# Attention's query and key slots kept over two layers, cleared by GpSimd, the first four batches loaded by the projection's sync program

## The chip, the cores and the metric

One Trainium2 chip, of which one core runs the kernel. The metric is the device time of one execution in microseconds (us): the median of the runs shown, and beside it one execution taken by the hardware profiler, whose span the views below divide up.

## What is computed

The reference passes x, 32 sequences of 256 tokens of 128 values in float32, through four layers, each a mixing part and a feed-forward part. Two parts are multi-head attention with 16 heads of 8 values, and they alone are touched here: the mixing part of the third layer (causal), and the first half of the fourth layer's feed-forward part (all keys, with biases). Cut to what matters:

```python
# third layer, x: (32, 256, 128)
Q, K, V = heads(x @ W_dq @ W_uq), heads(x @ W_dkv @ W_uk), heads(x @ W_dkv @ W_uv)
scores = where(causal, einsum('bqhd,bkhd->bhqk', Q, K) / sqrt(8), -inf)
out = einsum('bhqk,bkhd->bqhd', softmax(scores), V).reshape(B, S, 128) @ W_o
# fourth layer, inside its feed-forward part
q, k, v = split(x @ in_proj_w.T + in_proj_b, 3)
o = einsum('bhqk,bhkd->bhqd', softmax(q k^T / sqrt(8)), v)
x = x_normalised + o @ out_proj_w.T + out_proj_b
```

## The kernel before

The kernel is written engine by engine: each stage is a block in which every engine has its own program, and at the end of a block all engines wait for each other. Within a block semaphores order the work. "Layer 2" and "layer 3" below are the tags of the two attentions in the code (counting from 0): projection `p2` and attention `h2`, projection `p3` and attention `h3`.

**The projection** (`project`, L1929) runs over 16 units of 512 tokens with three buffers each. VectorE sets three value buffers to one (L1951) and then, for each unit, normalises four tiles (L391, in a helper: x less its mean, times the inverse deviation, both one value per partition). TensorE turns the tiles (L400) and multiplies by the query, key and value weights (L2006, L2011). Queries and keys are split into three bf16 parts each: ScalarE writes the first (L2028), VectorE subtracts it (L1962), ScalarE writes the second (L2036), VectorE subtracts again (L1972). The order on VectorE is unit n's normalisation, unit n-2's second subtraction, unit n-1's first; so eight normalising instructions (two units) come ahead of the first subtraction. SyncE (`store`, L2044) issues per unit six stores to `q_stack` and `k_stack` in device memory (L2050, L2051) and one of the values to `v_ones` (L2055), and at the end waits for the last stores (L2061 to L2063). In layer 2 GpSimd has nothing to do in this block; in layer 3 it adds a bias row to the normalised tiles (L1991) and writes them to `x2`.

**Attention** (`attend`, L2070) runs over 32 batches of one sequence, in four slots. A slot is a pair of tiles `sq` and `sk` (128 rows x 16 heads x 256 tokens, bf16), of which 48 rows are loaded, three more hold the maxima's parts (queries) or ones (keys), and the rest must be zero, and a tile `vb` for the values. When the block begins, VectorE clears one row tile `zrow` and the four `sq` and four `sk` (L2166 to L2169, each linked to the next by a semaphore), and the sums' bank `ps_o` (L2170), and casts the causal mask (L2173). SyncE loads the mask (L2132), waits until the tiles are clear (L2133), copies the rows of ones to the four `sk` (L2135), and loads four batches, four DMAs for each (`load`, L2137): queries (L2140), keys (L2142), zeros for the three rows (L2144), values (L2145). Only then does it go into its loop, where a later batch is loaded as soon as its slot is free.

TensorE waits for the clearing (L2241) and the ones (L2242), and at a batch's first head for its four loads (L2247). Then it is two batches ahead with the scores from which only the maxima are taken (L2252, for VectorE's L2181 to L2184); the maxima go through device memory into the three rows (L2156, L2158); the second scores (L2267) go through ScalarE's exponential (L2353, L2356), and the values are weighed with them (`weigh`, L2274, L2282).

What sets the order of the first loads:

```python
sp.wait_ge(chained, k_zero)                      # L2133: all eight slot tiles are clear
for u in range(SLOTS):
    sp.dma_start(sk[u][KR:KM, :, :], ones_rows).then_inc(ones_in[n_att], 16)
...
for b in range(SLOTS):                           # L2160
    load(b, b)
run(sp, step)
```

Of the kernel before, what the change touches and what calls it, by code (L numbers as in the profile page):

```python
# [17 lines left out]
ds = bass.ds  # L18

P = 128  # L20
# [152 lines left out]
def build(nc, x_in, pack_in, maskb_in, w0_in, w1_in, w3_in, out, ktab, ychan, q_stack, k_stack, ones_rows, v_ones,  # L173
          m_parts, xs1, xs3, ys):
    ctx = ExitStack()
    with ctx:
        pool = Semaphores(nc, ctx, 48)

        def sem(name):
            return ctx.enter_context(nc.semaphore(name))  # L180
# [27 lines left out]
        ones_in = [sem(f"ones_in{n}") for n in range(2)]  # L208
# [76 lines left out]
        for t, nf, choices in (("e1", F1 // P, 2), ("e3", F3 // P, 1)):  # L285
# [28 lines left out]
            loaded=[SlotSignal(pool, f"{t}_loaded{u}", 64, u, 4) for u in range(4)]) for t in ("h2", "h3")}  # L314
# [1614 lines left out]
        def project(tag, src, w, keep=None):  # L1929
# [4 lines left out]
            with ExitStack() as st:  # L1934
# [10 lines left out]
                with pool.loop_block(NU) as block:  # L1945
# [3 lines left out]
                    def _(dve):  # L1949
# [34 lines left out]
                        staggered(dve, NU, S, (0, normed), (2, split_on), (1, split))  # L1984

# [82 lines left out]
        SLOTS = 4  # L2068

        def attend(tag, causal, dst, w):  # L2070
# [10 lines left out]
            n_att = list(attns).index(tag)  # L2081
            scale = HD ** -0.5
            VW = HD + 1

            def at(name, b, k):

                return s[name].now(b, k)

            with ExitStack() as st:
                sq = [sb(f"{tag}_sq{u}", [P, NH, SEQ], BF16, stack=st) for u in range(SLOTS)]  # L2090
                sk = [sb(f"{tag}_sk{u}", [P, NH, SEQ], BF16, stack=st) for u in range(SLOTS)]
                zrow = sb(f"{tag}_zrow", [KM - KR, NH, SEQ], BF16, stack=st)
# [10 lines left out]
                if causal:  # L2103
                    msk = sb(f"{tag}_msk", [P, 3 * P], stack=st)
                    mskb = sb(f"{tag}_mskb", [P, 3 * P], BF16, stack=st)
# [19 lines left out]
                with pool.loop_block(NB) as block:  # L2125
                    k_zero = n_chain[0] + 2 * SLOTS + 1
                    k_set = k_zero + (2 if causal else 1)

                    @block.sync
                    def _(sp):  # L2130
                        if causal:
                            sp.dma_start(msk[:, :], maskb_in).then_inc(loaded, 16)  # L2132
                        sp.wait_ge(chained, k_zero)  # L2133
                        for u in range(SLOTS):
                            sp.dma_start(sk[u][KR:KM, :, :], ones_rows).then_inc(ones_in[n_att], 16)  # L2135

                        def load(b, u):  # L2137
                            cols = ds(b * SEQ, SEQ)
                            up = s["loaded"][u].sem
# [20 lines left out]
                        for b in range(SLOTS):  # L2160
                            load(b, b)
# [3 lines left out]
                    def _(dve):  # L2165
                        link(dve, dve.memset(zrow[:, :, :], 0.0))  # L2166
                        for u in range(SLOTS):
                            link(dve, dve.memset(sq[u][:, :, :], 0.0))
                            link(dve, dve.memset(sk[u][:, :, :], 0.0))  # L2169
                        link(dve, dve.memset(ps_o[:, :, :], 0.0))  # L2170
                        if causal:
                            dve.wait_ge(loaded, 32)
                            link(dve, dve.tensor_copy(mskb[:, :], msk[:, :]))  # L2173
# [66 lines left out]
                    def _(pe):  # L2240
                        pe.wait_ge(chained, k_set)  # L2241
                        pe.wait_ge(ones_in[n_att], 16 * SLOTS)  # L2242
# [148 lines left out]
        stats(x_res)  # L2391
        with ExitStack() as st2:
# [26 lines left out]
            project("p2", x_res, dict(qk=(w_qkv[:, 0, :], w_qkv[:, 1, :]), b=(None, None), v=w_qkv[:, 2, :], bv=None))  # L2419
        attend("h2", True, x_res, dict(o=c("wo2")))  # L2420
# [223 lines left out]
        with ExitStack() as st3:  # L2644
            x2 = sb("x2", [P, NT, D], stack=st3)
            project("p3", x_res, dict(qk=(c("wq3"), c("wk3")), b=(c("bq3"), c("bk3")), v=c("wv3"),
                                      bv=every_row("bv3")), keep=(x2, every_row("bo3")))
            attend("h3", False, x2, dict(o=c("wo3")))
            stats(x2)
            with ExitStack() as st:  # L2650
                chosen = sb("chosen3", [P, NT, E3], stack=st)
                gp = sb("m3_gp", [P, NT], stack=st)
                lg = sb("lg3", [P, NT, G3 + E3], stack=st)
                w = sb("w3", [P, E3, wide(F3)], stack=st)
                route("m3", x2, c("rt3"), c("rt3b"), G3 + E3, lg, None, (c("g1"), c("b1")), fetch=(w, w3_in))
                with ExitStack() as stm:
# [5 lines left out]
                    with nc.Block() as block:  # L2662
# [22 lines left out]
                        def _(act):  # L2685
# [3 lines left out]
                            act.activation(tmp[:, :, :], tmp[:, :, :], ACT.Exp).then_inc(acted, 1)  # L2689
                sorted_experts("e3", (chosen[:, :, :],), (gp[:, :],), x2, xs3, w, w3_in, F3, ACT.Relu)  # L2690
# [184 lines left out]
```

## Time and profile before

| | us |
|---|---|
| median of 3 runs | 3665.11 (3664.88 to 3665.14) |
| the profiled execution | 3657.41 |
| its span in the profile | 3655.6 |
| busy: TensorE matmuls, VectorE, ScalarE, GpSimd | 2652.4, 2398.9, 1687.0, 533.9 |
| projection and attention of layer 2 begin | 1730, 1837 |
| projection and attention of layer 3 begin | 2632, 2739 |

In the rows below PE is TensorE, PEld its weight loads, DVE VectorE, ACT ScalarE, POOL GpSimd, and SPq SyncE's queue, in which a DMA's row is its issue, not its transfer. `out<-in` are tiles with their buffer numbers and tags left out, so `h_sq` stands for the query slots and `p_nrm` for the projection's normalised tiles. A number in brackets at the end of a timeline row is the engine's idle time before it, with what ended it.

### The profile page before, as it was taken

How to read it: one execution, taken by the hardware profiler on the slowest of the kernel's cores; microseconds unless marked ns; L12 is line 12 of the kernel's file. 1: busy time of each engine (PE TensorE's matmuls, PEld its weight loads, DVE VectorE, ACT ScalarE, POOL GpSimd, SP SyncE). 2: the span in 40 equal slices, each digit the busy share in tenths (PEclk: the TensorE clock that was granted, in tenths of full speed). 3: DMA queues.
4: the chain of work that ended last, by engine and by line, in shares of the span. 5: the costliest groups of instructions: out<-in, count | busy, mean ns of one | idle time of the engine just before them, and what ended most of it. 6: DMA issues, size and time to landing. Idle time of an engine off the chain costs nothing. (4 is left out here: it accounts for less than half of the span.)

```text
span 3655.6 us, 79445 instructions
## 1 busy us (share of the span) xinstructions
PE 2652.4 (73%) x21602; PEld 1925.1 (53%) x21602; DVE 2398.9 (66%) x6429; ACT 1687.0 (46%) x4319; POOL 533.9 (15%) x545
## 2 busy tenths in 40 slices
PE   3556759999887667993649999966556999984180
PEld 1333443469787236993337777766322555543160
DVE  5825965258686424776757777746877888866267
ACT  2403513334463234762427677732243777762253
POOL 0000100000000465552000000000210000001553
PEclk7878959999997788996979999969797999995595
DMA  3095100100251111223955455300095555520123
GB/s 92 18 266 153 46 0 22 37 11 0 54 99 52 39 44 56 70 69 113 299 86 67 62 69 69 49 1 1 13 314 65 69 66 66 66 53 13 51 78 101
DMA packets 336083, 264.92 MB, mean 72 GB/s; under 512 B 23144, under 2 KB 317464, under 8 KB 335320
## 3 DMA queue, kind: packets, MB, share of 16 engines
q1 hardware_dynamic: 314224, 227.12, 30.5%
q0 software_dynamic: 12928, 26.70, 2.1%
q10 hardware_dynamic: 8704, 8.39, 0.8%
q8 instruction: 103, 1.69, 0.2%
q14 instruction: 124, 1.02, 0.1%
HBM read 145.70 MB, written 114.86 MB: 71 GB/s over the span
## 5 line engine op out<-in xcount | busy, mean ns | idle before, releaser
L2252 PE MATMUL h_ps<-h_sk,h_sq 128*128 128x256 bf16 (+1 forms) x2048 | 407.4, 268 | 122.2 <-DMA h_vb<-v_ones 100.1
L2267 PE MATMUL h_ps<-h_sq,h_sk 128*128 128x256 bf16 (+1 forms) x2048 | 393.2, 261 | 33.9 <-issue 15.6
L2184 DVE TENSOR_REDUCE h_mx<-h_ps 128x2 f32<-128x512 f32 x512 | 334.1, 685 | 82.9 <-PE h_ps L2252 65.4
L2356 ACT ACTIVATE h_pt<-h_ps 128x512 f32<-128x512 f32 x512 | 286.9, 593 | 65.2 <-PE h_ps L2267 54.5
L2252 PEld LDWEIGHTS h_ps<-h_sk,h_sq 128*128 128x128 bf16 x2048 | 174.1, 99 | 262.0 <-issue 125.0
L2353 ACT ACTIVATE h_pt<-h_ps 128x256 f32<-128x256 f32 x512 | 196.7, 384 | 113.1 <-PE h_ps L2270 111.2
L1603 POOL DMA_INDIRECT sorted_rows<-e_row,e_pos x192 | 185.1, 964 | 430.1 <-DVE e_row L1582 239.1
L2282 PE MATMUL h_ps_o<-h_pt,h_vb 128*9 128x256 f32 (+1 forms) x4096 | 243.3, 355 | 0.9 <-ACT h_pt L2356 0.5
L1793 POOL DMA_INDIRECT results<-e_y,e_ykey x208 | 211.8, 1018 | 192.9 <-DVE e_y L1782 170.5
L2267 PEld LDWEIGHTS h_ps<-h_sq,h_sk 128*128 128x128 bf16 x2048 | 198.5, 99 | 78.2 <-issue 20.1
L2181 DVE TENSOR_REDUCE h_mx<-h_ps 128x1 f32<-128x128 f32 x512 | 147.7, 289 | 127.9 <-PE h_ps L2255 116.1
L2234 POOL TENSOR_TENSOR h_mpart<-h_mrest,h_mpart 16x256 bf16<-16x256 f32 x64 | 42.4, 662 | 1190.3 <-ACT h_mpart L2382 1190.3
L2182 DVE TENSOR_REDUCE h_mx<-h_ps 128x1 f32<-128x256 f32 x512 | 212.4, 415 | 0.0
L1840 ACT ACTIVATE e_hid<-e_ps_h,e_wt 128x128 f32<-128x128 f32 x688 | 202.6, 369 | 20.6 <-PE e_ps_h L1814 14.2
L1814 PE MATMUL e_ps_h<-e_hT,e_wt 128*128 128x128 f32 x1376 | 197.5, 283 | 15.8 <-ACT e_hT L1835 8.3
L1750 DVE TENSOR_SCALAR e_wt<-w 128x1156 f32 (+1 forms) x208 | 140.7, 677 | 99.8 <-DVE e_y L1782 64.5
L2255 PE MATMUL h_ps<-h_mskb 128*128 128x128 bf16 x1024 | 200.3, 222 | 0.0
L1822 PE MATMUL e_ps_o<-e_wt,e_hid 128*128 128x128 f32 x1376 | 194.2, 279 | 6.4 <-ACT e_hid L1840 3.6
L1814 PEld LDWEIGHTS e_ps_h<-e_hT,e_wt 128*128 128x128 f32 x1376 | 173.3, 195 | 29.9 <-issue 18.0
L1822 PEld LDWEIGHTS e_ps_o<-e_wt,e_hid 128*128 128x128 f32 x1376 | 171.8, 193 | 10.4 <-ACT e_hid L1840 5.2
L2270 PE MATMUL h_ps<-h_mskb 128*128 128x128 bf16 x1024 | 171.0, 221 | 0.0
L1807 PE MATMUL e_ps_t<-pack,e_xt 128*128 128x128 f32 x208 | 58.0, 281 | 122.5 <-DMA e_xt<-sorted_rows 122.1
(428 smaller groups left out, 6201.5 us busy)
## 6 DMA issues: line engine op xcount, KB each, us to landing
h_sq<-q_stack SPq DMA_DIRECT2D x64, 384.0 KB
h_sk<-k_stack SPq DMA_DIRECT2D x64, 384.0 KB
sorted_rows<-pad SPq DMA_DIRECT2D x26, 520.0 KB, 10.5
e_xt<-sorted_rows SPq DMA_DIRECT2D x104, 130.0 KB
e_got<-results SPq DMA_DIRECT2D x24, 512.0 KB, 6.4
q_stack<-p_parts SPq DMA_DIRECT2D x32, 384.0 KB, 3.1
k_stack<-p_parts SPq DMA_DIRECT2D x32, 384.0 KB, 3.7
v_ones<-p_v SPq DMA_DIRECT2D x32, 288.0 KB, 2.7
```

Of the source, the lines that this page charges most:

```text
L1793: gp.indirect_dma_start(ys[:, :], bass.IndirectOffsetOnAxis(ap=key[m // 4][:, m % 4:m % 4 + 1], axis=0), y[m][:, :], None).then_inc(return ...
L1814: pe.matmul(ps_h[:, k, 0:P], wt[j % 4][:, f * P:(f + 1) * P], hT[j % 4][:, :], start=True, stop=True).then_inc(e_h.sem, 1)
L1822: ins = pe.matmul(o, hid_t[m][:, f, :], wt[m][:, f_dim + f * D:f_dim + (f + 1) * D], start=(f == 0), stop=(f == nf - 1))
L1840: act.activation(hid_t[j % 4][:, f, :], ps_h[:, (j * nf + f) % 4, 0:P], func, bias=wt[j % 4][:, o_b1 + f:o_b1 + f + 1]).then_inc(e_a.sem, 1)
L2182: dve.tensor_reduce(mx[:, h, 1:2], sv[:, 1, :], AX, ALU.max).then_inc(s["mx"].sem, 1)
L2184: dve.tensor_reduce(mx[:, h, :], sv, AX, ALU.max).then_inc(s["mx"].sem, 1)
L2252: ins = pe.matmul(o, sq[u][:, h, q * P:(q + 1) * P], sk[u][:, h, 0:nk], start=True, stop=not causal)
L2255: ins = pe.matmul(o[:, q * P:nk], mskb[:, 0:P], mskb[:, P:2 * P], start=False, stop=True)
L2267: ins = pe.matmul(o[:, q0:], sk[u][:, h, t * P:(t + 1) * P], sq[u][:, h, q0:], start=True, stop=not causal)
L2282: ins = pe.matmul(o, vb[u][:, t, HG * g + j, :], pt[g % 2][:, j, t, q0:], start=(t == 0), stop=(t == TPB - 1), skip_group_check=True)
L2353: act.activation(to[:, 0, :], sv[:, 0, :], ACT.Exp, scale=scale)
L2356: act.activation(to, sv, ACT.Exp, scale=scale).then_inc(s["ex"].sem, 1)
```

## The change

The eight tiles `sq` and `sk` are made once, ahead of layer 2's projection, and kept over both layers (`heads_in`); `zrow` is gone, and the zeros for the three rows come from rows of the first key slot that are never written. Layer 2's projection (`clear=True`) clears the eight tiles with memsets on GpSimd, loads and casts the mask, and copies the rows of ones, once for both layers. In both layers the projection's sync program, after its last store, waits for the stores of the first two units and loads queries, keys and zeros of the first four batches. Attention's own program loads only the values of those four; TensorE waits for them at the first weighing, and for the projection's loads at the first head of batches 0 to 3 (at batch 2 for slot 3 as well). Later batches are loaded as before. The routing's logits of the last feed-forward part (`lg3`) are freed earlier, which makes room.

```diff
-            loaded=[SlotSignal(pool, f"{t}_loaded{u}", 64, u, 4) for u in range(4)]) for t in ("h2", "h3")}
+            loaded=[SlotSignal(pool, f"{t}_loaded{u}", 64, u + 4, 4) for u in range(4)]) for t in ("h2", "h3")}
...
-        def project(tag, src, w, keep=None):
+        def project(tag, src, w, buffers, load, keep=None, clear=False):
...
                         staggered(dve, NU, S, (0, normed), (2, split_on), (1, split))
+                        if clear:
+                            dve.wait_ge(loaded, 32)
+                            link(dve, dve.tensor_copy(buffers["mskb"][:, :], buffers["msk"][:, :]))
+
+                    if clear:
+                        @block.gpsimd
+                        def _(gp):
+                            for u in range(SLOTS):
+                                gp.memset(buffers["sk"][u][:, :, :], 0.0).then_inc(cleared, 1)
+                                gp.memset(buffers["sq"][u][:, :, :], 0.0).then_inc(cleared, 1)
...
+                        if clear:
+                            sp.dma_start(buffers["msk"][:, :], maskb_in).then_inc(loaded, 16)
                         staggered(sp, NU, S, (0, store))
+                        if clear:
+                            sp.wait_ge(cleared, 2 * SLOTS)
+                            for u in range(SLOTS):
+                                sp.dma_start(buffers["sk"][u][KR:KM, :, :], ones_rows).then_inc(ones_in, 16)
+                        for j in range(SLOTS * SEQ // U):
+                            sp.wait_ge(*s["stored"][j].now(0, PARTS))
+                            sp.wait_ge(*s["v_stored"][j].now(0, 16))
+                        for u in range(SLOTS):
+                            load(sp, u, u, first_in[tag.replace("p", "h")][u])
                         for j in range(S):
                             last = len(range(j, NU, S)) - 1
                             sp.wait_ge(*s["stored"][j].now(last, PARTS))
...
-        def attend(tag, causal, dst, w):
+        def attend(tag, causal, dst, w, buffers, load):
...
-                        if causal:
-                            sp.dma_start(msk[:, :], maskb_in).then_inc(loaded, 16)
-                        sp.wait_ge(chained, k_zero)
-                        for u in range(SLOTS):
-                            sp.dma_start(sk[u][KR:KM, :, :], ones_rows).then_inc(ones_in[n_att], 16)
-
-                        def load(b, u):
-                            cols = ds(b * SEQ, SEQ)
-                            up = s["loaded"][u].sem
-                            sp.dma_start(sq[u][0:KR, :, :], q_stack.rearrange("h e a t -> (e a) h t")[:, :, cols]
-                                         ).then_inc(up, 16)
-                            sp.dma_start(sk[u][0:KR, :, :], k_stack.rearrange("h e a t -> (e a) h t")[:, :, cols]
-                                         ).then_inc(up, 16)
-                            sp.dma_start(sq[u][KR:KM, :, :], zrow[:, :, :]).then_inc(up, 16)
+                        def load_values(b, u, up):
                             sp.dma_start(vb[u][:, :, :, :].rearrange("p t h e -> p t (h e)"),
                                          v_ones[ds(b * TPB, TPB)].rearrange("t p w -> p t w")).then_inc(up, 16)
...
-                                load(b + 3, ahead(u, r, 3)[0])
+                                slot = ahead(u, r, 3)[0]
+                                load(sp, b + 3, slot, s["loaded"][slot].sem)
+                                load_values(b + 3, slot, s["loaded"][slot].sem)
...
                         for b in range(SLOTS):
-                            load(b, b)
+                            load_values(b, b, first_v[tag])
                         run(sp, step)
...
-                        link(dve, dve.memset(zrow[:, :, :], 0.0))
-                        for u in range(SLOTS):
-                            link(dve, dve.memset(sq[u][:, :, :], 0.0))
-                            link(dve, dve.memset(sk[u][:, :, :], 0.0))
                         link(dve, dve.memset(ps_o[:, :, :], 0.0))
-                        if causal:
-                            dve.wait_ge(loaded, 32)
-                            link(dve, dve.tensor_copy(mskb[:, :], msk[:, :]))
...
-                            if h == 0:
-                                pe.wait_ge(*s["loaded"][u].now(r, 64))
+                            if h == 0 and isinstance(b, int) and b < SLOTS:
+                                pe.wait_ge(first_in[tag][u], 48)
+                                if b == 2:
+                                    pe.wait_ge(first_in[tag][3], 48)
+                            elif h == 0:
+                                pe.wait_ge(*s["loaded"][u].last(r, 64))
...
+                            if isinstance(b, int) and b == 0 and g == 0:
+                                pe.wait_ge(first_v[tag], 16 * SLOTS)
...
+        heads_in = dict(
+            sq=[sb(f"h_sq{u}", [P, NH, SEQ], BF16) for u in range(SLOTS)],
+            sk=[sb(f"h_sk{u}", [P, NH, SEQ], BF16) for u in range(SLOTS)])
...
+        def load_heads(sp, b, u, up):
+
+            cols = ds(b * SEQ, SEQ)
+            sp.dma_start(heads_in["sq"][u][0:KR, :, :], q_stack.rearrange("h e a t -> (e a) h t")[:, :, cols]).then_inc(up, 16)
+            sp.dma_start(heads_in["sk"][u][0:KR, :, :], k_stack.rearrange("h e a t -> (e a) h t")[:, :, cols]).then_inc(up, 16)
+            sp.dma_start(heads_in["sq"][u][KR:KM, :, :], heads_in["sk"][0][64:64 + KM - KR, :, :]).then_inc(up, 16)
```

The change of `lg3` (its stack is closed before `sorted_experts`) and the semaphores' declarations are left out.

## Rows read from the trace of the kernel before

**Rows 1.** The page of the kernel before: head, part 5's costliest group, the value stores.
```profile
span 3655.6 us, 79445 instructions
...
L2252 PE MATMUL h_ps<-h_sk,h_sq 128*128 128x256 bf16 (+1 forms) x2048 | 407.4, 268 | 122.2 <-DMA h_vb<-v_ones 100.1
...
v_ones<-p_v SPq DMA_DIRECT2D x32, 288.0 KB, 2.7
```

**Rows 2.** Busy time by stretch: layer 2's projection, and the gap behind it.
```profile
core 0: us, PE busy (x) PEld busy (x) DVE busy (x) ACT busy (x) POOL busy (x), PEclk, DMA share, GB/s
1730.00:1836.00 106.00, 60.56 (x256) 34.71 (x256) 68.24 (x147) 44.05 (x80) 0.00 (x0) 0.87 0.88 282
1836.00:1871.00 35.00, 0.26 (x3) 0.29 (x4) 16.73 (x11) 0.00 (x0) 0.00 (x0) 0.50 0.43 50
```

**Rows 3.** Timeline, layer 2: end of the projection to attention's first matmul.
```profile
1833.46 0.45 SPq L2055 DMA_DIRECT2D v_ones<-p_v  x1
1836.82 0.35 SPq L2132 DMA_DIRECT2D h_msk<-in_masks  x1
1837.29 1.76 DVE L2166 MEMSET h_zrow<- 3x2048 uint32 x1 [14.89 <-PEq L164]
...
1857.15 1.21 SPq L2135 DMA_DIRECT2D h_sk<-ones_rows  x4
1857.31 0.48 DVE L2170 MEMSET h_ps_o<- 128x512 f32 x1 [0.18 <-DVE h_sk L2169]
...
1870.74 0.27 PE L2252 MATMUL h_ps<-h_sk,h_sq 128*128 128x128 bf16 x1 [52.66 <-DMA h_vb<-v_ones]
```

**Rows 4.** Timeline of SyncE's queue, layer 3: last store, then first and last load.
```profile
2734.90 0.45 SPq L2055 DMA_DIRECT2D v_ones<-p_v  x1
...
2759.79 0.34 SPq L2140 DMA_DIRECT2D h_sq<-q_stack  x1
...
2783.91 0.42 SPq L2145 DMA_DIRECT2D h_vb<-v_ones  x1
```

**Rows 5.** Timeline of TensorE, layer 3: first score matmul, first weighing of values.
```profile
2771.95 1.01 PE L2252 MATMUL h_ps<-h_sk,h_sq 128*128 128x256 bf16 x4 [47.48 <-DMA h_vb<-v_ones]
...
2798.93 1.05 PE L2282 MATMUL h_ps_o<-h_pt,h_vb 128*9 128x256 f32 x16
```

**Rows 6.** Groups of GpSimd's instructions by line and shape: two memsets.
```profile
L1397 POOL MEMSET pad<- 128x1032 f32 x2 | 1.9, 958 | 537.0 <-POOLq L340 537.0
...
L504 POOL MEMSET k_ones<- 48x256 bf16 x1 | 0.3, 302 | 0.0
```

**Rows 7.** Timeline, start of layer 3's projection: VectorE beside a GpSimd addition.
```profile
2633.75 3.23 DVE L391 TENSOR_SCALAR p_nrm<-x_res,mean,rstd 128x128 f32<-128x128 f32 x8
...
2635.06 1.32 POOL L1991 TENSOR_TENSOR x<-p_nrm,spread 128x512 f32 x1 [21.61 <-DVE p_nrm L391]
```

**Rows 8.** Timeline, start of layer 2's projection, where GpSimd has no work.
```profile
1730.52 0.54 DVE L1951 MEMSET p_v<- 128x576 f32 x1 [0.68 <-PEq L2398]
...
1732.55 2.14 DVE L391 TENSOR_SCALAR p_nrm<-x_res,mean,rstd 128x128 f32<-128x128 f32 x8
...
1738.43 0.69 DVE L1962 TENSOR_TENSOR p_rest<-p_ps_qk,p_parts 128x512 f32<-128x512 f32 x1 [3.74 <-ACT p_parts L2028]
...
1744.61 0.42 SPq L2050 DMA_DIRECT2D q_stack<-p_parts  x1
```

**Rows 9.** Timeline, last stage: 16 additions in a row on GpSimd, VectorE beside.
```profile
3617.85 22.68 POOL L2707 TENSOR_TENSOR x_res<-x_res,pack 128x512 f32 x16 [40.45 <-PEq L164]
...
3623.01 1.58 DVE L2724 TENSOR_TENSOR z_fin<-z_fin,x_res 128x512 f32<-128x512 f32 x1
3624.50 1.58 DVE L2718 TENSOR_TENSOR z_fin<-z_fin,pack 128x512 f32<-128x512 f32 x1
```

**Rows 10.** Timeline, a GpSimd memset with a one-element VectorE instruction beside it.
```profile
979.88 0.96 POOL L1397 MEMSET pad<- 128x1032 f32 x1 [537.04 <-POOLq L340]
979.92 0.15 DVE L1292 TENSOR_SCALAR l_hgb<-pack 128x1 f32<-128x1 f32 x1 [0.55 <-PEq L340]
```

More of the change, by code:

```diff
@@ L207, in build @@
         x_loaded = [sem(f"x_loaded{n}") for n in range(NT // 8)]
-        ones_in = [sem(f"ones_in{n}") for n in range(2)]
+        ones_in = sem("ones_in")
+        cleared = sem("cleared")
+        first_in = {t: [sem(f"{t}_first_in{u}") for u in range(4)] for t in ("h2", "h3")}
+        first_v = {t: sem(f"{t}_first_v") for t in ("h2", "h3")}
         kready = sem("kready")
@@ L1927, in build @@
         KM = KR + 3
-        def project(tag, src, w, keep=None):
+        SLOTS = 4
+        VW = HD + 1
+        def project(tag, src, w, buffers, load, keep=None, clear=False):
             fr, s = projections[tag]
@@ L2089, in attend @@
             with ExitStack() as st:
-                sq = [sb(f"{tag}_sq{u}", [P, NH, SEQ], BF16, stack=st) for u in range(SLOTS)]
-                sk = [sb(f"{tag}_sk{u}", [P, NH, SEQ], BF16, stack=st) for u in range(SLOTS)]
-                zrow = sb(f"{tag}_zrow", [KM - KR, NH, SEQ], BF16, stack=st)
+                sq, sk, mskb = (buffers[n] for n in ("sq", "sk", "mskb"))
                 vb = [sb(f"{tag}_vb{u}", [P, TPB, NH, VW], stack=st) for u in range(SLOTS)]
@@ L2102, in attend @@
                 oT = sb(f"{tag}_oT", [P, SEQ], stack=st)
-                if causal:
-                    msk = sb(f"{tag}_msk", [P, 3 * P], stack=st)
-                    mskb = sb(f"{tag}_mskb", [P, 3 * P], BF16, stack=st)
                 ps_1 = bank(f"{tag}_ps_1", st, 2)
@@ L2125, in attend @@
                 with pool.loop_block(NB) as block:
-                    k_zero = n_chain[0] + 2 * SLOTS + 1
-                    k_set = k_zero + (2 if causal else 1)
+                    k_set = n_chain[0] + 1
                     @block.sync
                     def _(sp):
-                        if causal:
-                            sp.dma_start(msk[:, :], maskb_in).then_inc(loaded, 16)
-                        sp.wait_ge(chained, k_zero)
-                        for u in range(SLOTS):
-                            sp.dma_start(sk[u][KR:KM, :, :], ones_rows).then_inc(ones_in[n_att], 16)
-                        def load(b, u):
-                            cols = ds(b * SEQ, SEQ)
-                            up = s["loaded"][u].sem
-                            sp.dma_start(sq[u][0:KR, :, :], q_stack.rearrange("h e a t -> (e a) h t")[:, :, cols]
-                                         ).then_inc(up, 16)
-                            sp.dma_start(sk[u][0:KR, :, :], k_stack.rearrange("h e a t -> (e a) h t")[:, :, cols]
-                                         ).then_inc(up, 16)
-                            sp.dma_start(sq[u][KR:KM, :, :], zrow[:, :, :]).then_inc(up, 16)
+                        def load_values(b, u, up):
                             sp.dma_start(vb[u][:, :, :, :].rearrange("p t h e -> p t (h e)"),
@@ L2391, in build @@
         stats(x_res)
+        heads_in = dict(
+            sq=[sb(f"h_sq{u}", [P, NH, SEQ], BF16) for u in range(SLOTS)],
+            sk=[sb(f"h_sk{u}", [P, NH, SEQ], BF16) for u in range(SLOTS)])
+        stm = ExitStack()
+        heads_in["msk"] = sb("h_msk", [P, 3 * P], stack=stm)
+        heads_in["mskb"] = sb("h_mskb", [P, 3 * P], BF16, stack=stm)
+        def load_heads(sp, b, u, up):
[3 more added lines that the diff above has]
+            sp.dma_start(heads_in["sq"][u][KR:KM, :, :], heads_in["sk"][0][64:64 + KM - KR, :, :]).then_inc(up, 16)
         with ExitStack() as st2:
@@ L2417, in _ @@
                         link(dve, dve.tensor_copy(w_qkv[:, :, :], ps_w[:, 1:4, 0:D]))
-            project("p2", x_res, dict(qk=(w_qkv[:, 0, :], w_qkv[:, 1, :]), b=(None, None), v=w_qkv[:, 2, :], bv=None))
-        attend("h2", True, x_res, dict(o=c("wo2")))
+            project("p2", x_res, dict(qk=(w_qkv[:, 0, :], w_qkv[:, 1, :]), b=(None, None), v=w_qkv[:, 2, :], bv=None),
+                    heads_in, load_heads, clear=True)
+        attend("h2", True, x_res, dict(o=c("wo2")), heads_in, load_heads)
+        stm.close()
         stats(x_res)
@@ L2646, in build @@
             project("p3", x_res, dict(qk=(c("wq3"), c("wk3")), b=(c("bq3"), c("bk3")), v=c("wv3"),
-                                      bv=every_row("bv3")), keep=(x2, every_row("bo3")))
-            attend("h3", False, x2, dict(o=c("wo3")))
+                                      bv=every_row("bv3")), heads_in, load_heads, keep=(x2, every_row("bo3")))
+            attend("h3", False, x2, dict(o=c("wo3")), heads_in, load_heads)
             stats(x2)
@@ L2652, in build @@
                 gp = sb("m3_gp", [P, NT], stack=st)
-                lg = sb("lg3", [P, NT, G3 + E3], stack=st)
                 w = sb("w3", [P, E3, wide(F3)], stack=st)
+                stl = ExitStack()
+                lg = sb("lg3", [P, NT, G3 + E3], stack=stl)
                 route("m3", x2, c("rt3"), c("rt3b"), G3 + E3, lg, None, (c("g1"), c("b1")), fetch=(w, w3_in))
@@ L2689, in _ @@
                             act.activation(tmp[:, :, :], tmp[:, :, :], ACT.Exp).then_inc(acted, 1)
+                stl.close()
                 sorted_experts("e3", (chosen[:, :, :],), (gp[:, :],), x2, xs3, w, w3_in, F3, ACT.Relu)
```

6 lines of the change are left out of this document (1 added, 5 removed).

## The prediction

> **What bounds the kernel now.** The page comes first: TensorE's costliest group, attention's score matmuls, sat idle for 100.1 us in all behind a load, in two stretches [rows 1]. Two attention layers, two stretches. The table by stretch then shows what they are: for the 35 us behind layer 2's projection TensorE is busy 0.26 us, VectorE 16.73, ScalarE and GpSimd nothing, while in the projection itself the DMA engines are 0.88 busy and GpSimd does nothing [rows 2]. So the projection runs at the pace of its stores, and the gap behind it holds a chain. The timeline names its links [rows 3]: the last store is issued at 1833.46, the block ends with its landing, VectorE clears nine buffers from 1837.29 to 1857.31 (20.0 us), only then does SyncE issue the four copies of the rows of ones and the loads, and the first score matmul starts at 1870.74. From the last store's issue (1833.91) that is 36.8 us. Layer 3 repeats it: 2735.35 to 2771.95, 36.6 us [rows 4, 5]. Nothing else covers these stretches, so what is saved there is saved from the span.
>
> The profiled execution took 3657.41 us around a span of 3655.6; the median of the runs shown is 3665.11, 7.7 us above it. I work out a difference on the profiled execution and add it to the median. A measurement of this kernel can tell about 0.2%, 7.3 us, from no change.
>
> **The change, part by part.**
>
> *Nine memsets leave VectorE in each layer.* That is 20.0 us of the gap each time, but their place at the head of the gap is taken by something else: the loads, which now stand in the projection's sync program, ahead of the block's end.
>
> *The loads, moved.* Twelve of the 16 first DMAs of each layer (queries, keys, zeros) are issued right behind the last store. What is queued behind them on SyncE is the end of the block, for which all engines wait. So their issue time is on the path, and it isn't short: in layer 3 the 16 took from 2759.79 to 2784.33, 24.5 us, which is far more than 16 times the 0.34 to 0.42 us of an unhindered one [rows 4]; the queue fills and SyncE is held to the pace of the transfers. The four value loads stay in attention. They are 144 of a batch's 936 KB by the code's shapes, so by bytes 20.8 us are left; if they cost only their own issue, 4 times 0.42, 22.9. With stores still landing ahead (2.7 us for one [rows 1]) it could be 25.6. I take 21.5, nearer to the bytes since the pace is that of transfers, and keep 20.8 to 25.6.
>
> *Layer 2:* SyncE is free at 1833.91 + 1.21 (the four copies of ones, which move along [rows 3]) + 21.5 = 1856.6. The handover to the next block: the last store landed about 1836.2, SyncE's next DMA was at 1836.82 and VectorE's first memset at 1837.29; with the one memset that stays (0.48) TensorE starts some 1.7 us after the block's end, at 1858.3. Against 1870.74 that is **12.4 us** earlier. *Layer 3* (no copies of ones): 2735.35 + 21.5 + 1.7 = 2758.6 against 2771.95, **13.4 us**. Both, 25.8; with the bounds 27.2 down to 17.6. The first batch has landed by then: in layer 3 its loads took 12.2 us from first issue to the first matmul. TensorE's extra wait for slot 3 comes with the third batch, over 20 us of VectorE's maxima later, and covers itself.
>
> *The value loads* are issued first thing in attention, behind what is left of the twelve. They are needed at the first weighing, 27.0 us after the first score matmul [rows 5]; four of them and the rest of the queue take perhaps half of that. No cost.
>
> *The mask* is loaded by SyncE while it waits for the first parts and cast by VectorE after its last unit, when it waits for SyncE's end anyway. No cost, unless VectorE became the last to finish; it has 38 us of room in the projection [rows 2].
>
> *Eight memsets on GpSimd in layer 2's projection.* GpSimd is idle there [rows 2], SyncE's wait for them comes some 100 us after the block's start, behind the last store. Their length: GpSimd's memset of 1032 elements took 958 ns, one of 256 bf16 302 ns, so 0.845 ns an element [rows 6]; 4096 elements make 3.55 us. All eight would be over by 1760, and as such they are hidden. Bounds: 1.8 us, if a zero fill of bf16 is written as 2048 words, as VectorE's are [rows 3], and 4.83 us, the bf16 row scaled up whole.
>
> *But they lie beside VectorE's normalisation.* The trace has no GpSimd memset beside such an instruction, so its price has to be bounded. The nearest row is at the start of layer 3's projection: eight normalising instructions took 3.23 us with a GpSimd addition running into them, 2.14 us in layer 2 without [rows 7, 8]. One of them was held, by 1.09 us, until the addition was nearly over. And in the last stage, where GpSimd has 16 additions in a row, VectorE's instructions start 1.50 us apart, one for each addition, and GpSimd's average is 1.42 us instead of 1.32 alone [rows 7, 9]: the two engines take turns, a whole instruction each. The lower bound is nothing: an addition reads SBUF and a memset doesn't, and if the hold is about reading, it vanishes. The upper bound is that each memset holds one normalising instruction to its end. I take the upper one, since the row of the very same instruction is a hold until the other's end.
>
> The Trainium skill's page "SBUF — State Buffer" (section "Who interferes with whom") says the same of one kind of VectorE instruction: one source, source and result in SBUF, running in a two-port mode; GpSimd's instruction and this one then exclude each other, whichever it is that GpSimd does. By that rule the memsets do hold it, and rows 7 agree for the addition.
>
> With turns, a pair costs 3.55 + 0.2 = 3.75 us. VectorE reaches its first normalising instruction at 1732.55, inside the first memset (from about 1730.5, when VectorE starts its own [rows 8]). It has eight of them ahead of its first subtraction, and there are eight memsets: the eighth gets through at 1730.5 + 8 x 3.75 = 1760.5. Then two subtractions of 0.69, four normalising instructions (1.07), ScalarE's turn and two more subtractions, 4.2 us in all, to the first store: 1764.7 instead of 1744.61, **20.1 us later**. As the projection runs at the pace of its stores, this is not made up: it passes to the end of the block.
>
> **The sum:** 20.1 - 12.4 - 13.4 = -5.7 us; 3651.7 us for the profiled execution, 3665.1 - 5.7 = **3659.4 us** for the median.
>
> **The rivals.**
>
> *No hold (27%).* The memset only writes, and VectorE's instruction is held only by what reads: it reads x and two columns of statistics, which speaks for it. A one-element instruction of the same kind ran at its usual 0.15 us inside a memset [rows 10], though one element may say little. Then only the 25.8 stays: 3639.3. On the same page of the Trainium skill stands that an instruction with two SBUF inputs contends only with a GpSimd instruction that reads SBUF; no run here shows that of a memset.
>
> *Short memsets (5%).* Filled as 2048 words they take 1.8 + 0.2 us in a pair; the eighth normalising instruction is through at 1746.6, the first store at 1750.8, 6.2 us late: 19.6 us gained, 3645.5.
>
> *Long memsets (10%), the slower side.* Place: the start of layer 2's projection. At 4.83 us each (the bf16 row [rows 6]) a pair is 5.03, the eighth is through at 1770.7, the first store at 1774.9, 30.3 late: 3665.1 + 4.5 = 3669.6. The point from which it decides: the change loses as soon as the first store is over 25.8 us late, behind 1770.4. If the loads also take their 25.6, the loss is 12.7.
>
> *Turns of one instruction (58%)* is the forecast, -5.7; its own range, with the loads' bounds and 3 us either way on the shift, is 3653 to 3668.
>
> **How the numbers follow.** The range, 3637 to 3669, reaches from just below the case without a hold to the case of long memsets; about 15% is left outside. Faster by over 0.2% (below 3657.8) are the cases without a hold and with short memsets, 32%, and some three tenths of the forecast's, 17%: 0.49. Slower by over 0.2% (above 3672.4) is a part of the long memsets: 0.06. The rest, 0.45, is within 0.2%.
>
> **What would show it right or wrong.** Right: eight GpSimd memsets near 3.5 us from about 1730 on; the first eight normalising instructions of layer 2 spread over some 27 us, one for each memset; the first store near 1765; the first score matmul of layer 2 near 1878, some 8 us later than now, that of layer 3 13 us earlier in its stage; SyncE's twelve load issues taking over 20 us ahead of the block's end. Wrong: the normalising instructions of layer 2 at their 0.34 us each (no hold); loads that SyncE issues in 5 us (then the gap falls by far more); a first weighing that waits for values; a GpSimd still busy when SyncE comes to its wait.

## The result, and the profile after

The changed kernel takes 3702.34 us (3699.67 to 3707.2) against 3664.99 us for the kernel before on the same chip: ratio 1.0104, 95% interval 1.0091 to 1.0117. It is 37 us **slower**; 3659.4, some 6 us faster, was forecast. Its profiled execution has a span of 3699.0 us, 43 us over that of before [rows 1].

The stretches that the prediction was about come first. In the page's head and its group of score matmuls, the 100.1 us behind a load [rows 1] are gone, and 74.6 us behind VectorE's one remaining memset (line 2173, the first thing VectorE does in attention's block) took their place:

```profile
span 3699.0 us, 79449 instructions
...
L2256 PE MATMUL h_ps<-h_sk,h_sq 128*128 128x256 bf16 (+1 forms) x2048 | 412.1, 271 | 134.1 <-DVE h_ps_o L2173 74.6
```

The timeline at the start of layer 2's projection (start us, us, engine, line) shows GpSimd's memsets beside VectorE's normalisation:

```profile
1735.71 3.51 POOL L1999 MEMSET h_sk<- 128x4096 bf16 x1 [54.18 <-POOLq L2418]
1735.90 0.54 DVE L1957 MEMSET p_v<- 128x576 f32 x1 [0.68 <-PEq L2418]
1737.93 12.22 DVE L394 TENSOR_SCALAR p_nrm<-x_res,mean,rstd 128x128 f32<-128x128 f32 x8
...
1751.27 6.08 DVE L394 TENSOR_SCALAR p_nrm<-x_res,mean,rstd 128x128 f32 x4
...
1758.70 0.42 SPq L2066 DMA_DIRECT2D q_stack<-p_parts  x1
```

Eight normalising instructions take 12.22 us in place of 2.14 [rows 8]; the instructions on line 394 tell how, by their lengths (min/median/max in ns):

```profile
L394 DVE TENSOR_SCALAR p_nrm<-x_res,mean,rstd x10: 1179/3423/3607, 1737.9 to 1751.5; 128x128 f32<-128x128 f32 x8, 128x128 f32 x2
```

Most last as long as a memset, but two of them start 0.25 us apart and are both held by the same one. The first store comes 22.8 us behind the first memset of the value tiles; before, 14.1 [rows 8]. So the hold costs 8.7 us at the first store and 10.4 at the last (1849.23 against 1833.46 [rows 3], less the 5.4 us by which the stage began later). The end of the projection, and attention's first matmul:

```profile
1849.23 0.45 SPq L2071 DMA_DIRECT2D v_ones<-p_v  x1
1849.72 1.64 SPq L2081 DMA_DIRECT2D h_sk<-ones_rows  x4
1851.54 0.34 SPq L2408 DMA_DIRECT2D h_sq<-q_stack  x1
...
1871.15 3.08 SPq L2410 DMA_DIRECT2D h_sq<-h_sk  x1
...
1875.77 0.29 PE L2256 MATMUL h_ps<-h_sk,h_sq 128*128 128x128 bf16 x1 [41.95 <-DVE h_ps_o L2173]
```

From the last value store to the first score matmul 26.5 us, before 37.3 [rows 3]. SyncE's twelve loads took 22.7 us ahead of the block's end. In layer 3 the same stretch fell from 37.1 [rows 4, 5] to 22.2:

```profile
2733.45 0.45 SPq L2071 DMA_DIRECT2D v_ones<-p_v  x1
...
2755.66 1.03 PE L2256 MATMUL h_ps<-h_sk,h_sq 128*128 128x256 bf16 x4 [32.66 <-DVE h_ps_o L2173]
```

The hold's 10.4 us less the two gaps' 10.7 and 14.8 is a gain of 15 us. What took it and 37 us more lies where the change edits nothing, in layer 3's attention loop. The maxima of its scores (the instruction's first and last start) span 473.3 us before and 530.5 after, **57.2 us more**; before:

```profile
L2184 DVE TENSOR_REDUCE h_mx<-h_ps x512: 669/681/693, 2772.6 to 3245.9; 128x2 f32<-128x512 f32 x171
```

and after:

```profile
L2184 DVE TENSOR_REDUCE h_mx<-h_ps x512: 668/681/693, 2756.4 to 3286.9; 128x2 f32<-128x512 f32 x171
```

The instructions are as long as they were. What is new is idle time of VectorE that no wait explains ("issue"). Its waits in the steady part of layer 3 (us in total, times, longest), before:

```profile
DVE h_mx L2184 <- PE h_ps L2252: 55.4, 122, 0.8
DVE h_mx L2184 <- DVE h_nm L2223: 1.5, 6, 0.3
```

and after:

```profile
DVE h_mx L2184 <- PE h_ps L2256: 59.8, 113, 1.8
DVE h_rec L2191 <- issue: 27.8, 6, 5.2
DVE h_mx L2184 <- issue: 18.7, 13, 3.0
```

Six times: this stretch holds six of the seven turns of the loop. The timeline of one turn shows where; the negation of the maxima (line 2223) is the last instruction of the loop's body, and behind it VectorE stands still for 2.79 us and, three maxima later, for 4.38 (a number in brackets is the idle time ahead of the row):

```profile
2854.06 0.18 DVE L2223 TENSOR_SCALAR h_nm<-h_mx 128x32 f32<-128x32 f32 x1
2857.03 1.89 DVE L2184 TENSOR_REDUCE h_mx<-h_ps 128x2 f32<-128x512 f32 x3 [2.79 <-issue]
2863.29 0.21 DVE L2191 RECIPROCAL h_rec<-h_ps_s 128x8 f32<-128x8 f32 x1 [4.38 <-issue]
```

TensorE's clock follows. In the stretches of the second standstill and of what comes behind it (start and end, us, busy time of TensorE, its weight loads, VectorE, ScalarE and GpSimd, then the granted clock) it falls from 0.90 to 0.53, near the lower of its two levels, 1.2 of 2.4 GHz, after TensorE had been busy 1.70 us of 6.00:

```profile
2858.00:2864.00 6.00, 1.70 (x16) 1.28 (x13) 1.59 (x5) 1.99 (x4) 0.00 (x0) 0.90 1.12 121
2864.00:2870.00 6.00, 5.59 (x35) 3.07 (x36) 3.83 (x9) 2.31 (x5) 0.66 (x1) 0.53 0.00 0
```

Over the steady part it is 0.94, before 1.00. This adds little: a turn became 8.2 us longer (57.2 in seven), of which VectorE's idle time is 7.7 (46.5 in six).

So the suspect is the jump back, and with it the place of the loop's code. The nine memsets that leave VectorE in each layer also leave its program. In the compiled programs, counted without labels, layer 3's loop has 274 instructions and runs from 3143 to 3416 before and from 3129 to 3402 after (14 places and not 18, as the loop of layer 3's projection has four more). Layer 2's has 338, from 2036 before and from 2027 after.

The Trainium skill's page "Runtime: NRT & Kernel Launch" (section "Instruction fetch mechanics") says that an engine's program is brought in blocks of 256 instructions, that most engines hold two, and that a taken branch whose target is in neither waits for a fetch. By that rule a loop of 274 stalls at each turn if it lies over three blocks. Whether it does depends on where the program begins in its block, which nothing here shows; but "no idle time in layer 3 before, some after, some in layer 2 before (9.2 us), none after" leaves, as an estimate by that rule, only places 187 to 195 for the first instruction.

The traces show transfers that fit. Among the profile's DMA queues is one of the kind "instruction", number 14. What it moved in the steady part of layer 3 (transfers, MB, share of the DMA engines), before (2850 to 3240 us):

```profile
q14 instruction: 2, 0.02, 0.0%
```

and after (2850 to 3280 us):

```profile
q14 instruction: 31, 0.25, 0.2%
```

That is about five transfers of 8 KB in a turn, and one of them falls in each of the two standstills shown above (2854.2 to 2857.1 and 2858.9 to 2863.3 us). No row says whose instructions a transfer brings or how large a block is, so blocks of 256 are not shown here.

### The profile page after: what moved, and what is told of

Read it like the earlier page. It is cut to its first block and busy times, and to the rows that moved or that the text cites. A ratio compares the mean times of both kernels' runs of the same rounds, so it can differ in the third digit from the quotient of the medians.

```text
span 3699.0 us, 79449 instructions
## 1 busy us (share of the span) xinstructions
PE 2667.0 (72%) x21602; PEld 1939.0 (52%) x21602; DVE 2386.5 (65%) x6411; ACT 1686.9 (46%) x4319; POOL 560.9 (15%) x553
## 5 line engine op out<-in xcount | busy, mean ns | idle before, releaser
L2256 PE MATMUL h_ps<-h_sk,h_sq 128*128 128x256 bf16 (+1 forms) x2048 | 412.1, 271 | 134.1 <-DVE h_ps_o L2173 74.6
```

The lines of the kernel that those rows point to most:

```text
L2256: ins = pe.matmul(o, sq[u][:, h, q * P:(q + 1) * P], sk[u][:, h, 0:nk], start=True, stop=not causal)
```

## The experiments

Times in us; "attention" is from the first to the last start of a layer's maxima in the profiled execution (the kernel before: 496.0 and 473.3). Each run stands beside the kernel before on its own chip, so the ratio is what to compare.

```
kernel                     this      before    ratio (95%)               attention 2, 3
changed                    3702.34   3664.99   1.0104 (1.0091, 1.0117)   486.0  530.5
e1_vec_pad15_l3            3645.5    3668.72   0.9934 (0.9917, 0.995)    490.4  473.4
e2_vec_pad3_l3             3701.45   3668.72   1.0094 (1.0077, 1.011)    489.3  523.9
e3_before_vec_shift        3731.5    3668.72   1.0175 (1.0158, 1.0192)   497.5  528.2
e4_vec_pad15_l2            3645.37   3668.72   0.9938 (0.9922, 0.9955)   488.5  473.3
e5_late_clear              3635.64   3661.04   0.9927 (0.9915, 0.994)    487.8  473.8
e6_loads_back              3622.12   3661.04   0.9892 (0.9878, 0.9906)   491.5  475.5
e7_pe_pad120_l2            3654.04   3661.04   0.9981 (0.9973, 0.999)    487.9  473.6
e8_late_clear_pe_pad       3651.79   3661.04   0.9975 (0.9964, 0.9986)   488.4  474.3
e9_loads_back_clear_u12    3612.74   3661.28   0.9874 (0.9853, 0.9894)   494.6  476.1
e10_vec_as_before          3643.67   3661.28   0.9956 (0.9941, 0.9971)   492.1  473.4
```

**Is it the place of the loop's code?** Three kernels change nothing else. Two waits for the same long satisfied semaphore make one instruction. The edit in the changed kernel, on VectorE ahead of attention's loop:

```
 link(dve, dve.memset(ps_o[:, :, :], 0.0))
+if tag == "h3":
+    for _ in range(30):
+        dve.wait_ge(chained, k_set)
```

> The changed kernel with fifteen instructions more in VectorE's program, waits that are long satisfied, ahead of layer 3's attention loop; they bring that loop, which the change had moved 14 instructions up, to one place below where it stood before. Nothing else differs. Theory (the place of the loop's code in VectorE's program): the two stalls of VectorE at each turn of the loop's back-branch go, layer 3's attention from its first to its last 128x16 maximum's normalisation (the negation of the maxima) takes about 474 us and not 530, and the run about 3645 us (3638 to 3653). Rival 1 (the slots kept for both layers, their place in SBUF, or the zeros now read out of a slot make layer 3 slower): 530 us and about 3702 us stay. Rival 2 (the earlier first loads collide with something in layer 3): the same 3702.

Measured: 3645.5, and layer 3 at 473.4. VectorE's waits there are those of the kernel before again, the instruction queue moves 2 transfers in them (2850 to 3220 us), and TensorE's granted clock is 1.00:

```profile
DVE h_mx L2187 <- PE h_ps L2259: 53.5, 117, 0.8
DVE h_mx L2187 <- DVE h_nm L2226: 1.5, 6, 0.3
```

With 6 in place of 30 (three instructions):

> The same edit with three instructions in place of fifteen. Theory: layer 3's loop has 274 instructions; in blocks of 256 it lies over two blocks or three, by where it begins. From the layers that stall (layer 2 before the change, layer 3 after) and those that do not, the place of the program's first instruction in its block is fixed to 187 to 195, and three instructions do not carry the loop over the boundary (that takes 4 to 12). So the stalls stay, layer 3 takes about 530 us and the run 3702 (3696 to 3708). Rival (some other effect of extra waits, or of delaying VectorE at that point): a fifth of the gain of fifteen, about 3690, or all of it, 3645.

Measured: 3701.45, layer 3 at 523.9. The idle time is as large as in the changed kernel (44.9 against 46.5 us), but all of it now stands ahead of a maximum, none ahead of the reciprocal: the standstills move with the code. The instruction queue moves 32 transfers (2850 to 3280 us).

```profile
DVE h_mx L2187 <- PE h_ps L2259: 59.6, 124, 1.8
DVE h_mx L2187 <- issue: 44.9, 12, 5.7
```

The kernel before, with 484 such waits (242 instructions) at that place:

> The kernel before, and none of the change, with 242 instructions (long satisfied waits) in VectorE's program ahead of layer 3's loop. 242 is 256 less 14, so that the loop lies in its block as it does in the changed kernel. Theory: the stalls appear in the kernel before, layer 3's attention goes from 473 to about 530 us and the run to about 3722 us (3705 to 3735); the waits themselves run while VectorE has nothing to do ahead of the first scores. Rival 1 (kept slots, zeros read out of a slot, loads): no part of the change is here, so layer 3 stays at 473 and the run at 3665, up to 15 more where the waits themselves are not hidden.

Measured: 3731.5, 62.8 above the kernel before. Layer 3 takes 528.2, with the changed kernel's two rows, and 32 transfers in the instruction queue (2880 to 3310 us):

```profile
DVE h_rec L2194 <- issue: 27.0, 6, 5.6
DVE h_mx L2187 <- issue: 18.8, 13, 3.0
```

That is 54.9 us from the place of the code alone; about 11 more are the waits themselves, which were not hidden (layer 3's first maximum comes 11.4 us behind the first score matmul, 2779.40 to 2790.8; in the kernel before 0.7). The two make some 3 us more than the run's 62.8, which is within what two traces differ by elsewhere. The rivals, slots, zeros and loads, fall in all three: layer 3's loss comes and goes with VectorE's code.

**And layer 2?** The same 30 waits under `if tag == "h2":`

> The changed kernel with the fifteen instructions ahead of layer 2's attention loop and not layer 3's. Both loops move by fifteen. Theory: layer 2's loop (338 instructions) then lies over three blocks again, as it did before the change, and its attention takes about 496 us and not 486; layer 3's lies over two and takes 474 and not 530; the run about 3655 us (3647 to 3664), some 10 above the run with the fifteen ahead of layer 3. Rival (the extra waits help by delaying VectorE ahead of layer 3's loop, not by their place): layer 3 stays at 530 and the run at 3702.

Layer 3 as expected. Layer 2's idle time came back at half size (4.4 us), but not its 496 us. The instruction transfers came back in full: 62 in layer 2 (1950 to 2350 us), 61 in the kernel before, 32 in the changed kernel. So their number does not set how much idle time shows. With 18 waits ahead of layer 2 and 12 more ahead of layer 3, layer 2's loop lies exactly as before:

> The changed kernel with nine instructions ahead of layer 2's attention loop and six more ahead of layer 3's on VectorE, so that layer 2's loop lies in its block exactly as in the kernel before, and layer 3's one place below. Theory: layer 2's attention shows VectorE's idle time of about 9 us again and takes about 496 us from its first maximum to its last, as in the kernel before, and not the 486 to 490 of the kernels without it; layer 3's takes 474; the run about 3652 us (3645 to 3658). Rival (fifteen instructions ahead of layer 2 gave 4.4 us of idle time and 488.5; the place does not set it alone): about 488 and 3645.

The idle time is there, larger than before (9.2), with 61 transfers:

```profile
DVE h_mx L2183 <- PE h_ps L2261: 87.0, 145, 3.9
DVE h_mx L2183 <- issue: 16.8, 11, 4.0
```

but the layer takes 492.1, 2 to 6 us more than in the six kernels without the standstills that have their loads in the projection (486.0 to 490.4), and not 10. The first row says why: VectorE's wait for TensorE fell to 87.0 us from the changed kernel's 100.5, and with the idle time it is 103.8. In layer 2 VectorE waits for TensorE anyway, and a standstill takes the place of a wait in good part. In layer 3 TensorE waits for VectorE, and a standstill is paid in full and passed on; the waits of TensorE's weight loads there, before and after:

```profile
PEld h_ps L2252 <- DVE h_mx L2184: 79.9, 207, 0.5
```

```profile
PEld h_ps L2256 <- DVE h_mx L2184: 113.0, 185, 5.8
```

The run's time settles no price: its ratio is 0.0022 above that of e1_vec_pad15_l3 (8 us), about as much as the two intervals leave open, and 0.9956 of the 3668.72 on that kernel's chip would be 3652.6, the time expected. The idle time came as expected, the layer's 496 us did not.

**The hold.** In the kernel of the fifteen instructions, GpSimd begins later:

```
 def _(gp):
+    gp.wait_ge(*s["lo"].now(1, 2))
     for u in range(SLOTS):
```

> The changed kernel with the fifteen instructions ahead of layer 3's loop, and in it GpSimd's eight memsets begun only when the second unit's query and key parts are done (some 21 us later), when SyncE's stores already set the pace of the projection. Theory (the hold of VectorE's normalisation by the memsets delays only the filling of the projection's pipeline, 8.7 us between the traces before and after): the first store comes 8 to 9 us earlier, the gap behind the projection with it, and the run takes about 3637 us (3632 to 3642) against 3645.5 with the fifteen instructions alone. Rival (the 8.7 us are scatter of the stages ahead, or the projection makes them up): 3645. Rival 2 (the memsets hold VectorE as long at any place, and it has no room): 3645 or more.

The ratio moved by 0.0007, within its interval: rival 2. The timeline shows both halves of it:

```profile
1749.74 0.42 SPq L2067 DMA_DIRECT2D q_stack<-p_parts  x1
...
1754.44 3.51 POOL L2000 MEMSET h_sk<- 128x4096 bf16 x1 [71.87 <-DVE p_parts L1978]
1756.10 5.60 DVE L394 TENSOR_SCALAR p_nrm<-x_res,mean,rstd 128x128 f32 x4
...
1764.61 4.27 DVE L394 TENSOR_SCALAR p_nrm<-x_res,mean,rstd 128x128 f32 x4
...
1772.46 7.06 DVE L394 TENSOR_SCALAR p_nrm<-x_res,mean,rstd 128x128 f32 x4
...
1848.34 0.46 SPq L2072 DMA_DIRECT2D v_ones<-p_v  x1
```

The first store comes 12.6 us behind the stage's start (1737.1), not 22.8, so the hold is what delayed it. But the hold moved along, to the fourth group and on (four instructions take 1.11 unheld), and from first to last the stores took 98.6 us, not the changed kernel's 90.5: they had little in hand there. From the stage's start to the last store it is 111.2 us, in the changed kernel 113.3.

**The loads.** In the kernel of the fifteen instructions, back to attention:

```
-for u in range(SLOTS):
-    load(sp, u, u, first_in[tag.replace("p", "h")][u])
...
 for b in range(SLOTS):
+    load(sp, b, b, first_in[tag][b])
     load_values(b, b, first_v[tag])
```

> The changed kernel with the fifteen instructions ahead of layer 3's loop, with the twelve first loads of each layer issued at the start of attention's sync program again, each batch's before its values' as in the kernel before; the slots kept, the clearing on GpSimd and the four copies of ones stay in the projection. Theory: the loads take SyncE the same 20 to 23 us wherever they stand; what the move saves is the end of the block between the last store and the first load, about 3 us a layer (1833.91 to 1836.82 in the kernel before), and the rest of layer 3's 14 us comes from the memsets gone from VectorE. About 3651 us (3646 to 3657). Rival (the move of the loads carries most of the gain): 3665 or more.

Both were wrong: **it is faster without the move**, 3622.12 us, by 0.0042 of the ratio (15 us) beside the fifteen instructions alone. Layer 2 and layer 3 in its timelines:

```profile
1847.45 0.46 SPq L2071 DMA_DIRECT2D v_ones<-p_v  x1
...
1850.98 0.34 SPq L2410 DMA_DIRECT2D h_sq<-q_stack  x1
...
1860.90 0.26 PE L2258 MATMUL h_ps<-h_sk,h_sq 128*128 128x128 bf16 x1 [28.93 <-DMA h_sq<-h_sk]
...
2720.85 0.45 SPq L2071 DMA_DIRECT2D v_ones<-p_v  x1
...
2733.32 1.01 PE L2258 MATMUL h_ps<-h_sk,h_sq 128*128 128x256 bf16 x4 [22.98 <-DMA h_sq<-h_sk]
```

From the last value store to the first score matmul 13.5 and 12.5 us, with the loads in the projection 26.5 and 22.2. The block's end costs the 3 us that I put on it, but TensorE then starts when the first batch has landed, while SyncE issues the others beside it; in the projection's program all twelve stand ahead of the block's end. Of the 22.8 us some is given back: with the loads beside it, attention takes a few us longer. So the whole gain of the change comes from the slots that are kept and cleared early, and the moved loads take part of it back.

**Loads back, and the clearing still later,** `s["lo"].now(12, 2)`:

> The kernel with the loads back in attention (and the fifteen instructions ahead of layer 3's loop), and in it GpSimd's memsets begun only when the query and key parts of unit 12 of 0 to 15 are done. By then VectorE has one group of four normalising instructions left and is 7 us ahead of the stores (last split ended at 1821.8, its first store was issued at 1828.60 in the kernel before). Theory (the hold costs only where a normalising instruction meets a memset and the stores have nothing in hand): from the first memset of the projection's value tiles to its last store 103 us as in the kernel before and not 113, and the run about 10 us below the kernel with the loads back, 3612 us (3608 to 3617). The memsets end near the last store, so up to 2 us of this can go to SyncE's wait for them. Rival (some other part of the change slows the projection): 113 us stay and the run stays at 3622.

Measured 3612.74, with 101.6 us from the stage's start (1737.66) to the last store:

```profile
1811.49 3.51 POOL L2000 MEMSET h_sk<- 128x4096 bf16 x1 [128.12 <-DVE p_parts L1978]
1814.68 7.53 DVE L394 TENSOR_SCALAR p_nrm<-x_res,mean,rstd 128x128 f32<-128x128 f32 x4
...
1839.21 0.45 SPq L2072 DMA_DIRECT2D v_ones<-p_v  x1
```

One group is held, 7.53 us, and the stores don't notice. That prices the hold at 10 to 12 us of the projection (113.4 in e6_loads_back, 102.9 in the kernel before). The run's ratio fell by 0.0018 (7 us), which the two intervals don't tell from nothing or from 10. This version beats both kernels: 0.9874 of the kernel before.

**TensorE.** Its idle time in layer 2 looked like VectorE's, so 240 waits stood ahead of its loop there, in the fifteen-instruction kernel and in that of the late clearing:

```
 pe.wait_ge(chained, k_set)
+if tag == "h2":
+    for _ in range(240):
+        pe.wait_ge(chained, k_set)
```

> The changed kernel with the fifteen instructions ahead of layer 3's loop, and 120 instructions (long satisfied waits) more in TensorE's program ahead of layer 2's loop. Before and after, TensorE shows 15 us of idle time at the first score matmuls of layer 2's attention (matmul into the second bank of scores) that no wait explains, in 6 turns of the loop out of 6, and none in layer 3. Layer 2's loop has 1860 instructions of TensorE, layer 3's 1346. Theory (a loop that lies over one block more than TensorE can hold loses 2.5 us at each turn; 120 instructions bring it away from the edge): that idle time goes, and the run gains up to 7 x 2.5 = 17 us: 3628 us (3626 to 3638), the lower gain where VectorE is then the one waited for. Rival (the idle time is a wait of another kind): it stays, 3645 us.

> All three edits together: fifteen instructions ahead of layer 3's loop on VectorE, the memsets begun late, 120 instructions ahead of layer 2's loop on TensorE. Theory: the two gains lie in different stretches and add up: 3645.5 - 8.7 - 15 = 3622 us (3617 to 3633). Rivals: 3637 if TensorE's idle time is of another kind, 3630 if the memsets' hold cost nothing.

Both failed. The idle time stayed (15.5 us in e1_vec_pad15_l3), and the waits stood on the path: from the last value store (1848.24) to the first score matmul (1888.24) 40.0 us, 13.4 more. In layer 2 (1950 to 2350 us) a second instruction queue, number 8, moves 56 transfers of 16 KB in the kernel before and in the changed one, some nine a turn, and 57 here; in layer 3's steady part it moves two at most. So this idle time too goes with instruction transfers, and the shift ended neither. Why they come at both places of the loop that were tried stays open.

```profile
PE h_ps L2277 <- issue: 14.6, 6, 2.7
```

## Why the prediction was wrong

- **The sum left a term out.** I costed the nine memsets by their 20.0 us each layer and not by the instructions that they take out of VectorE's program. Their going moved layer 3's loop to a place where VectorE stands still at each turn: +57.2 us between the traces, and a ratio of 1.0104 against the 0.9934 of the kernel with fifteen instructions more. This term alone turned a gain into a loss. The instructions' count could have been read from the kernel before; that it would decide could not, as where the program begins in its block was unknown until both kernels had been seen. Some risk of it could have been counted: by the Trainium skill's rule above, as an estimate, 17 of 256 places put a loop of 274 over three blocks.
- **Turns of one instruction: mis-sized.** The hold is real and follows the memsets (3.51 to 3.65 us each, 3.55 forecast). But each memset lets two normalising instructions through, not one: 12.22 us for the eight, against 28 forecast; the first store 8.7 us late, against 20.1; 10.4 at the end of the projection. The rival without a hold falls. The Trainium skill's rule of exclusion ("SBUF — State Buffer", "Who interferes with whom") agrees with the trace on the hold: 12.22 us for the eight, 2.14 with GpSimd idle.
- **The loads' issue: right,** 22.7 us against 21.5; the copies of ones took 1.64 against 1.21.
- **The gaps: right in size.** Layer 2's fell by 10.7 us (12.4), layer 3's by 14.8 (13.4). But I never asked what the gap would be with the memsets gone and the loads left where they were. It is 13 us in each layer, and 15 us of the run by ratio.
- **Layer 2's attention** became 5.6 to 10 us shorter (490.4 and 486.0 against 496.0), for which I had no term. The traces divide it. From the first maximum to the negation behind the fifth batch's maxima the four kernels with the loads in attention take 67.6 to 69.5 us (before: 1871.5 to 1939.14), the eight with the loads in the projection 63.1 to 65.2 (after: 1876.6 to 1939.70): 2 to 6 us go with the loads beside the first batches. The rest takes 428.1 to 429.7 in the three kernels with 9 us or more of VectorE's standstills, 423.3 in the one with 4.4 us, and 422.9 to 426.1 in the eight without: 2 to 7 us go with the standstills. One trace of a kernel is all there is, and the same loop takes 486.0 to 490.4 in six of them, so neither size is firm.

With the forecast's three terms as measured (10.4 - 10.7 - 14.8 = -15.1) and layer 2's attention, -5.6, the sum is -20.7; the kernel with the loop's place put right measured -23.2. With the loop's +57.2 it comes to +36.5, measured +37.4. An agreement this close is partly luck: with the changed kernel's own -10.0 for layer 2 the sum would be +32.1, and its profiled span is 43.4 us longer, of which 5.4 came about ahead of layer 2's projection.

## What to carry to other kernels

An edit that adds or removes instructions on an engine moves every later loop of that engine. After any edit, look in the engine's loops for idle time without a releaser that comes at each turn, and in the profile's instruction queues for transfers that were not there before. Where the others wait for that engine, try a few harmless instructions ahead of the loop before blaming the edit itself. When a wait is cut by moving work ahead of a barrier, ask what only the first piece of that work has to precede: work that follows piecewise is better left behind the barrier. And GpSimd's work that holds VectorE's instructions is free where the queue behind VectorE has something in hand, not wherever GpSimd itself is idle.

## What was not expected of the hardware

- VectorE's standstill at a loop's jump back cost about 7.7 us of idle time a turn (46.5 us in six), in two pieces up to 5.2 us; 8.2 us of layer 3 a turn (57.2 in seven). Three instructions more shifted them to another instruction; fifteen removed them, and with them all but 2 of some 31 instruction transfers.
- A GpSimd memset of 3.6 us holds two of VectorE's normalising instructions at once, and is hardly slowed itself: 3.51 to 3.65 us in the changed kernel, 3.51 to 3.71 in e9_loads_back_clear_u12, where one group of four normalising instructions is all that meets them.
- 484 long satisfied waits (242 instructions) on VectorE delayed it by about 11 us that nothing hid, 240 (120 instructions) on TensorE by 13.4.
